# Layer norm's epsilon as a third triple of the statistics in an eight-core Flamingo block

**Profile.** How to read it: one execution, slowest core, us unless ns; L and a number is a source line. 1 busy time by engine, 2 the same in 40 slices (tenths; PEclk the granted TensorE clock), 3 DMA queues, 4 the chain that set the end, 5 groups by cost and what they waited for, 6 DMA issues and landing times.

```text
span 56.0 us, 1466 instructions; the slowest of 8 cores (55.1 to 56.0 us)
## 1 busy us (share of the span) xinstructions
PE 47.5 (85%) x543; PEld 34.9 (62%) x543; DVE 38.8 (69%) x125; ACT 29.6 (53%) x69; POOL 25.1 (45%) x55
## 2 busy tenths in 40 slices
PE   4999659897999999799999999999999794967300
PEld 2336439665767777465789999999998551613000
DVE  2815479989898095772496877679878866889850
ACT  0823387953199469707699775407388304324000
POOL 5953670019988897808152730000291032362600
PEclk9999999999999999999999999999999999999955
DMA  0697999998100000000000000000000000000011
GB/s 0 85 312 148 228 203 310 316 345 287 52 12 0 0 0 0 12 0 0 0 12 0 6 0 6 0 12 0 0 6 0 0 0 0 0 0 0 0 47 47
DMA packets 1591, 3.42 MB, mean 61 GB/s; under 512 B 176, under 2 KB 1200, under 8 KB 1328
## 3 DMA queue, kind: packets, MB, share of 16 engines
q1 hardware_dynamic: 1296, 3.05, 20.5%
q10 hardware_dynamic: 288, 0.28, 1.7%
HBM read 3.20 MB, written 0.13 MB: 59 GB/s over the span
## 4 chain that ended last, share of the span: by engine, by line
PE 58%; DVE 16%; DMA 9%; issue 5%; ACT 5%; POOL 2%; ACTq 1%; POOLq 0%; DVEq 0%
PE ps L1091 11%; DMA first_sb<-w_first 9%; PE ps L1027 9%; PE ps L958 4%; PE ps L961 4%; PE ps L1073 4%; PE ps L995 3%; PE ps L1074 3%; PE ps L1075 3%; DVE acc L784 3%; PE ps L1000 2%; PE ps L1128 2%; DVE inv_sum L734 2%; DVE kdiag L681 2%; DVE k_st L666 2%
## 5 line engine op out<-in xcount | busy, mean ns | idle before, releaser
L364 POOL TENSOR_TENSOR rstd<-var_e,half_neg 128x1 f32<-128x1 f32 (+1 forms) x7 | 4.1, 583 | 15.9 <-DVE var_e L647 15.9
L1150 PE MATMUL ps<-const-float32-0.0 128*128 128x512 bf16 x24 | 7.9, 473 | 0.8 <-PEq L1225 0.8
L1091 PE MATMUL ps<-w_sb,h_sb 128*128 128x128 f32 x64 | 8.4, 279 | 0.0
L551 ACT ACTIVATE probs<-ps 128x512 f32<-128x512 f32 x10 | 5.6, 596 | 4.7 <-PE ps L1000 4.6
L1091 PEld LDWEIGHTS ps<-w_sb,h_sb 128*128 128x128 f32 x64 | 7.6, 192 | 0.2 <-issue 0.2
L712 DVE TENSOR_REDUCE neg_max<-ps 128x4 f16<-128x616 f32 x8 | 6.3, 803 | 0.8 <-PE ps L961 0.7
L784 DVE SCALAR_TENSOR_TENSOR acc<-ps,wx,acc 128x128 f32<-128x128 f32 x14 | 4.9, 351 | 1.5 <-PE ps L1091 1.0
L576 ACT ACTIVATE h_sb<-ps 128x512 f32<-128x512 f32 x8 | 4.6, 590 | 2.2 <-PE ps L1075 2.1
L1073 PE MATMUL ps<-xn_hi,w_hi 128*128 128x128 f16 x32 | 5.7, 219 | 0.0
L1075 PE MATMUL ps<-xn_hi,w_lo 128*128 128x128 f16 x32 | 5.7, 219 | 0.0
L1074 PE MATMUL ps<-xn_lo,w_hi 128*128 128x128 f16 x32 | 5.7, 219 | 0.0
(11 more groups left out here) (193 smaller groups left out, 111.7 us busy)
## 6 DMA issues: line engine op xcount, KB each, us to landing
w_sb<-w SPq DMA_DIRECT2D x2, 1024.0 KB, 10.5
rest_sb<-w_rest SPq DMA_DIRECT2D x1, 263.5 KB, 6.4
ctxw_sb<-w_ctx SPq DMA_DIRECT2D x1, 193.0 KB, 5.6
mask_sb<-mask SPq DMA_DIRECT2D x1, 154.0 KB, 5.1
ctx_wk_sb<-ctx_wk ACTq DMA_DIRECT2D x1, 148.5 KB, 3.4
x_sb<-x SPq DMA_DIRECT2D x1, 128.0 KB, 3.2
first_sb<-w_first ACTq DMA_DIRECT2D x1, 128.0 KB, 5.3
out<-x SPq DMA_DIRECT2D x2, 64.0 KB, 1.6
```

Of the source, the lines that this page charges most:

```text
L551: nc.scalar.activation(probs[:, s, u, :], bank(SCB + n % 2), ACT.Exp).then_inc(probs_ready, 1)
L1091: last = nc.tensor.matmul(down_place(s, e), h_sb[:, s, 2 * e + c, :], w2_sb[:, 2 * e + c, :], start=(c == 0), stop=(c == 1))
L1150: nc.tensor.matmul(bank(idle), zero.broadcast_to([P, P]), zero.broadcast_to([P, 4 * P]), start=True, stop=True)
```

**Starting point.**

| | before |
|---|---|
| time, median of 3 runs | 57.77 us (57.66 to 59.15) |
| time of the profiled execution | 57.81 us |
| its span on the slowest core, and on all cores | 56.0 us, 55.1 to 56.0 us |
| TensorE busy | 47.5 us (85%) |
| VectorE busy | 38.8 us (69%), 125 instructions |
| ScalarE busy | 29.6 us (53%) |
| GpSimd busy | 25.1 us (45%) |

**Reference program.**

```python
def _layernorm(x, axis=-1, eps=1e-05):
    m = jnp.mean(x, axis=axis, keepdims=True)
    v = jnp.var(x, axis=axis, keepdims=True)
    return (x - m) / jnp.sqrt(v + eps)

x = x + tanh(g_xattn[0]) * xattn0(_layernorm(x), ctx, mask)       # 16 heads of 8
x = x + tanh(g_ffn[0])   * moe(_layernorm(x))                     # 8 experts, the best 2 of each token
x = x + tanh(g_xattn[1]) * xattn1(_layernorm(x), ctx)             # one head, cosine features of the keys
x = x + tanh(g_ffn[1])   * fp8_linear(_layernorm(x))              # bf16, rounded to float8_e4m3
```

**Change tried.**

`bn_stats` writes two triples for a row of 128: number of elements, mean, and number times variance, for the even and for the odd elements. `bn_aggr` merges triples into mean and variance. After the change the buffer has room for a third triple with the number 0, the mean 0 and the value 128 * 1e-5, which is written once at VectorE's start. The aggregate reads three triples, its variance holds epsilon, and the addition `var_e` with the wait ahead of it is gone. GpSimd reads `mv` itself.

```diff
-        stats = sb("stats", [P, 4, ST, 6], F32)
+        stats = sb("stats", [P, 4, ST, 9], F32)
...
-        var_e = sb("var_e", [P, 4, ST], F32)
...
-                nc.gpsimd.tensor_tensor(rstd[:, n, t], var_e[:, n, t], half_neg[:, t], ALU.pow
+                nc.gpsimd.tensor_tensor(rstd[:, n, t], mv[:, n, t, 1], half_neg[:, t], ALU.pow
                                         ).then_inc(rstd_ready[s], 1)
...
             def norm(n, tiles, src):
                 for s in tiles:
-                    last = nc.vector.bn_stats(stats[:, n, s, :], src(s))
+                    last = nc.vector.bn_stats(stats[:, n, s, 0:6], src(s))
                 settled(last)
+                if n == 0:
+                    dve.wait_ge(eps_set, 2)
                 for s in tiles:
                     last = nc.vector.bn_aggr(mv[:, n, s, :], stats[:, n, s, :])
-                settled(last)
-                t = slice(tiles[0], tiles[-1] + 1)
-                nc.vector.tensor_scalar(var_e[:, n, t], mv[:, n, t, 1], EPS, None, ALU.add
-                                        ).then_inc(var_ready[tiles[0]], 1)
+                last.then_inc(var_ready[tiles[0]], 1)
...
+            nc.vector.memset(stats[:, :, :, 6:9], 0.0).then_inc(eps_set, 1)
+            dve.wait_ge(eps_set, 1)
+            nc.vector.memset(stats[:, :, :, 8:9], P * EPS).then_inc(eps_set, 1)
             nc.vector.memset(kdiag[:, :, :, :].rearrange("p g j t -> p (g j t)").bitcast(F32), 0.0).then_inc(kdiag_zero, 1)
```

More of the change, by code:

```diff
@@ L252, in flamingo_half @@
             "x_in mask_in first_in ctx_in ctxw_in rest_in w1_in w2_in kern_in stored")
-        half_set, peak_ready = sem("half_set"), sem("peak_ready")
+        half_set, peak_ready, eps_set = sems("half_set peak_ready eps_set")
         kern_v_set, kern_r_set, kern_q_set = sems("kern_v_set kern_r_set kern_q_set")
```

**Forecast.** The end was set by one chain from the second tile's last statistics through `mv`, `var_e`, GpSimd's power, scaling and fp8 rounding to the last product. Sum: 57.77 - 0.22 + 0.02 = 57.57 us; predicted 57.55, range 57.2 to 57.9.

**Effect.** The edit hardly moved the run time (-0.45%).

| | before | after |
|---|---|---|
| time, median of 20 runs each | 57.55 us (57.36 to 59.15) | 57.39 us (57.03 to 57.74) |
| ratio to before | | 0.9955, 95% interval 0.9935 to 0.9975 |
| span of the slowest core in the profile | 56.0 us | 55.2 us |
| VectorE busy, instructions | 38.8 us, 125 | 37.8 us, 120 |

The kernel is faster by 0.45%, 0.26 us (57.55 x 0.0045; by the interval 0.14 to 0.37 us). Ratios and intervals are worked out from the runs in which no die was slowed, and not as the quotient of the medians, which lie 0.16 us apart. The 0.8 us between the two spans is not the gain: they are of different cores, and the first 7 us vary from core to core with the loads.

What follows compares the result with a forecast made beforehand.

Steps and rivals of the forecast that it cites:

- The term: Last norm, second tile: `var_e` with its hand-over gone saves 0.22 us, less 0.02 for the longer aggregate; gain 0.20 us.
- the other six places: The normalizations other than the last of the second tile: removing the step there was expected to bring nearly nothing.
- The step that failed: Third norm, second tile: VectorE idles 0.31 us for TensorE, so a step less only makes that wait longer.
- Both ways early: Last norm: 0.22 us less for GpSimd and for VectorE's own order; `xb` waits for both, everything to the last store moves.
- The strongest way to be slower: Aggregate of three triples doubles from 0.18 to 0.36 us on last chain and a second place: 57.9 us.
- The two new memsets: Ahead of the first statistics: a few tenths of a microsecond, fitting where VectorE idles 1.24 us for x.

**Why the prediction was right, and where it was not.**

The forecast was 57.55 us, 0.22 us under the 57.77 us then known, with a range of 57.2 to 57.9. Measured were 57.39 us against 57.55 us for the kernel before over 20 runs each, ratio 0.9955, which is 0.26 us less (0.14 to 0.37). That the time lies in the range proves little: the kernel before, at 57.55 us, lies in it too, and is the forecast figure itself. The gain of 0.22 us is what can be judged. The place and the direction held; a term of 0.08 us was put at nothing, and the mechanism at the end was only half right. The forecast stands because that term is small, not because its reasoning was complete.

- **The main cause: one step less in front of VectorE's rounding of the first tile, in the last norm.** The forecast said that `var_e` with its hand-over cost 0.22 us there, less 0.02 for the longer aggregate, and that it moved the end whole. In the traces the kernel took 4.24 us before and 4.03 after from the last aggregate to the start of the addition that makes the last output rows. With the third triple in this norm alone it took 4.03 us there too, and the time fell from 57.65 to 57.41 us, ratio 0.9951 (0.992 to 0.9981). The term held: 0.20 forecast, 0.21 measured.
- **"Nearly nothing" at the other six places: true for five, not for one.** With the triple in five places, without the last two norms of the second tile, the ratio was 1.0000 (0.9965 to 1.0036), and no stretch of the trace measured from `k_st`, the first attention's keys, on changed by more than 0.01 us. But in the third norm of the second tile the stretch from the statistics to the scores `s_sb` fell from 1.54 to 1.46 us, and with the triple there alone it fell by the same 0.08 us. The step that failed was to read slack off VectorE's idle 0.31 us ahead of the residual `x`: the next operation in VectorE's order, `s_sb`, needs `rstd` too, and before the change `rstd` came last: `x` started 1.08 us after these statistics before and 1.07 after, and `s_sb` moved all the same. 0.21 + 0.08 us make 0.29 us, within the measured 0.14 to 0.37; the times alone can't tell 0.21 from 0.29.
- **Both ways early: not needed.** The forecast took the removed step out of GpSimd's input and out of VectorE's order alike, and saw `xb` wait for both. `xb` does, but `xb` doesn't set the end. When GpSimd's input alone was held back, `xb` was as late as before (1.07 us after the aggregate) and the addition for the last rows still started at 4.07 us. When VectorE did an addition that nobody reads after signalling GpSimd, it started at 4.28 us and the whole gain at this place was gone. The end goes from the first tile's rounding over its product and ScalarE to GpSimd's addition `y_b`. Its end moved from 2.43 to 2.22 us after the aggregate, and from there to the second tile's last `y_s` it took 1.17 us before and after.
- **Why `xb` has slack.** On GpSimd, the second tile's row scale stands behind the first tile's `y_b` in the list of steps: before, its input was ready at 51.18 us, `y_b` ended at 51.87 and the scale's first step started at 51.97. On VectorE, `fh` of the second tile ended 0.08 us after `y_b` in the kernels before and after, at a duration of 0.38 us. With `xb` late it started 0.33 us into `y_b`, took 0.23 us, and made up for most of the delay. The Trainium skill (SBUF — State Buffer, section "SBUF: two separate sides") says that a GpSimd operation and a VectorE operation in a 2-port mode, or with two inputs in SBUF while GpSimd reads SBUF, take one shared pair of ports under an exclusive lock, and that the one which starts later is blocked until the other is through. Beside `y_b` the traces agree, 0.38 against 0.23 us. Beside GpSimd's power `rstd` they don't: with VectorE's addition kept, `fh` of the first tile started 0.02 us into `rstd`, took 0.24 us and ended 0.29 us ahead of it (49.60 against 49.89), and before, `fw`, which reads `fh` and `fv` from SBUF, ran from 49.98 to 50.27 us inside `rstd` (49.89 to 50.44) at its usual 0.29 us. So a lock for as long as the profile shows the GpSimd operation doesn't fit every row, and no run took `y_b` away: that the port is the cause beside `y_b` is argued and not shown.
- **The price of a step.** Three more additions with their waits lengthened the stretch to the last rows by 0.57 us, 0.19 each. The forecast took 0.22 us, the distance from aggregate to addition. The removal brought 0.21 because 0.29 us from aggregate to `fh` became 0.11, and the 0.58 us from `fh` to the start of `xq_t`, the end of the rounding, became 0.55.
- **The strongest way to be slower didn't come.** It feared an aggregate of three triples at twice the 0.18 us. It takes 0.196 us against 0.182.
- **The two new memsets.** They were to fit ahead of the first statistics, and did. Together they put the first large memset 0.17 us later (1.22 against 1.05 us), and VectorE still idled 0.75 us for x.

**What to carry to other kernels.**

A constant that is added to a statistic can go into the merging operation itself, as one more triple. The runs here measure its time alone; the variances of the input rows are near 1, so check the value 1e-5 by itself before you rely on it. It is worth the step only where the step is on the path: here one of seven places gave 0.21 us, one 0.08 and five nothing that could be seen. An operation that reads two late results must be checked against the end of each of them; the idle time of the operation ahead of it is no measure of slack. And when one step feeds two engines, hold one way back at a time to see which of them the end follows.

**What the runs showed of the hardware.**

- `bn_aggr` takes 14 ns more for nine inputs than for six (196 against 182 ns).
- A VectorE addition on one column with a wait for its own end costs 0.19 us in a row of such steps, with 0.15 us shown as busy.
- A bitwise VectorE operation on 128x128 took 0.38 us when it started 0.12 us into a GpSimd addition of two 128x128 bf16 tiles, 0.23 us when it started 0.33 us into it, and 0.24 us when it started 0.02 us into GpSimd's power on one column (0.55 us), though they share no data. At the start of the rounding, ahead of that power, it took 0.18 and 0.22 us.
- Stretches inside the kernel, as given in the table, agreed within 0.03 us on eight cores, while the time of one kernel varied from 57.03 to 57.74 us; `k_hi`, right after the loads, started between 6.39 and 7.30 us on the cores of one execution.
